# Float16 pairs for the float32r pairs, and the first graph layer's input transposed by a DMA

## The chip, the cores and the metric

One core of one Trainium2 chip. The metric is the device time of one launch in microseconds (us); the kernel before has a median of 1538.97 us in 3 runs (1538.31 to 1539.6). The profile is of one execution of the same program.

## The reference, cut to what matters

```python
# x: (128, 64, 384); adj: (128, 64, 64), about a quarter of it nonzero; D = 384, 12 heads of 32
h = max(layernorm(x), 0)                                  # eps 1e-5
q, k, v = heads(h @ Wq + bq), heads(h @ Wk + bk), heads(h @ Wv + bv)
s = q @ k.T / sqrt(32) + beta * adj;  s = where(adj > 0, s, -9e15)
x = x + softmax(s) @ v                                    # attention inside each graph of 64 nodes
h = max(layernorm(x), 0)
for r in range(2):                                        # two graph layers, the stages "E" and "F"
    a = softmax(h @ h.T / sqrt(384)) * adj
    a = a / (sum(a) + 1e-10)
    hl, hs, hr = h @ Wl[r].T + bl[r], h @ Ws[r].T + bs[r], h @ Wr[r].T + br[r]
    c = (a * upper) @ hl + diag(a) * hs + (a * lower) @ hr
    h = relu(layernorm(c, eps=1e-12) * ln_w[r] + ln_b[r])
out = x + h
```

## The kernel before, in words

The 128 graphs are worked on in 32 units of 4 graphs: 256 rows, in two tiles (T = 2) of 128 rows, each of two graphs. Each engine runs `body(i)` for i = -1 to 34, written out at both ends and a hardware loop between. In one body unit i is in the attention stage, unit i-1 (`uE`) in the first graph layer, unit i-2 (`uF`) in the second, and unit i-3 (`uO`) in the last normalization. The order on every engine is the order of the text in its `body`; engines meet only at semaphores.

Matrix products keep about float32's precision with pairs: a value is split in a high part and a rest, and three products (rest by high, high by rest, high by high) are added in one PSUM bank. Queries, keys, values and probabilities are already float16 pairs (`scores`, L440; `attend`, L462). The weights, the inputs `hT` of the projections, the attention matrices of the graph layers (`a_half`, `a_masked`) and the weighted values (`d_half`) are float32r pairs.

TensorE's order in a body: `project` (L368, QK: 54 matmuls of 256 columns), 6 float32 transposes of `z1` (TE), 6 of `c_E` (TF), `dense` for V (18 of 384 columns), `similarity` for E and for F (L392, L393), `scores` (S, 72 of 64 columns), `weigh` for F with its attention flip (DF, AF: 54 of 384 columns), transposes of the probabilities (P, L451) and of the next unit's `x_ln` (TA), `weigh` for E (DE), `context` for F (CF, L420, 12 of 384 columns), AE, the rest of DE, `attend` (O, 72 of 33 columns), `context` for E (CE). `FILLS` lists this order of PSUM fills; banks are given out in turn from it, and `wait_bank` makes a fill wait for the last reader of its bank.

The first graph layer's input is made like this: VectorE finishes the statistics of `x_res` (`norm_stats("1")`, at the end of its body), GpSimd makes `rstd` and `shift`, ScalarE writes `z1` (`norm_apply`, L543, two passes), TensorE transposes it (L360), ScalarE writes the rectified high part (`relu_hi`, L550) and VectorE the rest (`relu_lo`, L844). `similarity` writes the high-by-high product and the cross terms side by side in one bank; ScalarE copies the first (L569) and VectorE adds the second (L855).

VectorE's body begins with `query_key_lo` for bank 0 (L949), and goes on with bank 1, the last normalization of uO (L962, L967), bank 2, `relu_lo`, the output sum (L978), the mask and `v_lo` (L983, L987, L990), the similarity softmax of E and of F, the score sums (L934), and so on to the statistics of `x_res` and of `c_E` (L827).

SyncE issues all DMAs from one queue, in order, each after its waits. In a body: qx (waits `q_lo` 3, `q_hi` 3; L308), the output (waits `out_ready`, which L978 raises; L318), `x_old <- x_mid` (L323), then, after this one's landing (`x1_moved`, L327), `x_mid <- x_res` (L328), then after its landing (`x1_aged`, L332) `x_res <- x`, then `adj_F`, `adj_E`, `adj0` and, after TA, `x_ln` (L346):

```python
if live(u - 1):
    sp.wait_ge(sem["x1_aged"], due("x1_aged", u - 1))
    sp.dma_start(x1_old[:, :, :], x1_mid[:, :, :]).then_inc(sem["x1_moved"], 16)
if live(u):
    if live(u - 1):
        sp.wait_ge(sem["x1_moved"], due("x1_moved", u - 1))
    sp.wait_ge(sem["x1"], due("x1", u))
    sp.dma_start(x1_mid[:, :, :], x_res[:, :, :]).then_inc(sem["x1_aged"], 16)
```

Of the kernel before, what the change touches and what calls it, by code (L numbers as in the profile page):

```python
# [27 lines left out]
F32R = mybir.dt.float32r  # L28
# [19 lines left out]
LN_EPS = (1e-5, 1e-5, 1e-12, 1e-12)  # L48
MASKED = -9000000000000000.0

# [4 lines left out]
def wround(r, which):  # L55
# [9 lines left out]
    [("QK", k) for k in range(3)] + [("TE", 0), ("TE", 1)]  # L65
# [7 lines left out]
for _g, _k in FILLS:  # L73
# [3 lines left out]
       "TE": 1, "UE": 1, "DE": 1, "AE": 1, "CE": 1,  # L77
# [3 lines left out]
def banks():  # L81
# [17 lines left out]
    "qx_moved": 16 * HC, "x1_aged": 16, "x1_moved": 16, "stored": 16,  # L99

    "z0": 2, "z1": 2, "zE": 2, "q_hi": 6, "tA_hi": 2, "tA_full": 2, "tE_hi": 2, "tF_hi": 3, "tF_full": 3, "v_hi": 2,
    "u_hhE": 2, "u_hhF": 2, "expE": 1, "expF": 1, "d_hiE": 4, "d_hiF": 4,
    "a_hiE": 1, "a_hiF": 1, "exp0": 2, "p_hi": 8,

    "q_lo": 6, "tE_lo": 2, "v_lo": 2, "a_loE": 1, "a_loF": 1, "d_fullE": 4, "d_fullF": 4, "hsE": 2, "hsF": 2,
    "u_sumE": 2, "u_sumF": 2, "u_maxE": 1, "u_maxF": 1, "u_subE": 1, "u_subF": 1,
# [14 lines left out]
def build(nc, x, adj, weights, cols, rows, biases, beta, out):  # L121
    U = x.shape[0] // UG
    ctx = ExitStack()
    with ctx:
# [3 lines left out]

        w_hi = sb("w_hi", [P, 9, C, D], F32R)
        w_lo = sb("w_lo", [P, 9, C, D], F32R)  # L130
# [14 lines left out]
        hT = {s: sb(f"hT_{s}", [P, C, 2, UN], F32R) for s in "AEF"}  # L145
# [57 lines left out]
        bias_in = ctx.enter_context(nc.semaphore("bias_in"))  # L203
        w_hi_done = ctx.enter_context(nc.semaphore("w_hi_done"))
# [3 lines left out]
        dve_const = ctx.enter_context(nc.semaphore("dve_const"))  # L208

# [30 lines left out]
        def last_read(g, k):  # L240

            return {
                "QK": ("q_lo", 2 * k + 2), "V": ("v_lo", k + 1), "S": ("s_sum", k + 1),
                "P": ("p_lo", 2 * k + 2), "O": ("o_ready", k + 1), "TF": ("tF_hi", 2 + k),
                "TE": ("tE_lo", k + 1), "TA": ("tA_hi", k + 1),
                "U" + g[1:]: ("u_sum" + g[1:], 2), "A" + g[1:]: ("a_lo" + g[1:], 1),
                "D" + g[1:]: (("hs" + g[1:], k // 3 + 1) if k % 3 == 1
                              else ("d_full" + g[1:], 2 * (k // 3) + (k % 3) // 2 + 1)),
                "C" + g[1:]: ("c_ready" + g[1:], k + 1),
            }[g]  # L250
# [17 lines left out]
        def _(sp):  # L268
# [29 lines left out]
            def body(i):  # L298
# [25 lines left out]
                if live(u):  # L324
# [3 lines left out]
                    sp.dma_start(x1_mid[:, :, :], x_res[:, :, :]).then_inc(sem["x1_aged"], 16)  # L328
                if live(u + 1) and live(u):
                    sp.wait_ge(sem["x1_aged"], due("x1_aged", u))  # L330
                    sp.wait_ge(sem["z1"], due("z1", u))
# [21 lines left out]
        def _(pe):  # L353
# [19 lines left out]
            def dense(out_ap, w, h_, t):  # L373

                n = 0
                for c in range(C):
                    for hh, wh in ((1, w_hi), (0, w_lo), (0, w_hi)):
                        last = nc.tensor.matmul(out_ap, h_[:, c, hh, t * P:(t + 1) * P], wh[:, w, c, :],  # L378
# [4 lines left out]
            def similarity(i, g, stage_):  # L383
                wait_bank(pe, i, g, 0)
                h_ = hT[stage_]
                for t in range(T):
                    tile = slice(t * P, (t + 1) * P)
                    both = ps(g, 0)[:, t * 2 * P:(t + 1) * 2 * P]
                    cross = ps(g, 0)[:, t * 2 * P + P:(t + 1) * 2 * P]
                    for c in range(C):  # L390

                        nc.tensor.matmul(both, h_[:, c, 0, tile], h_[:, c, :, tile], start=(c == 0), stop=False)  # L392
                        last = nc.tensor.matmul(cross, h_[:, c, 1, tile], h_[:, c, 0, tile], start=False, stop=(c == C - 1))  # L393
                last.then_inc(filled[g], 1)

            def weigh(i, g, stage_, r, t):
                for which in range(3):
                    wait_bank(pe, i, g, 3 * t + which)
                    dense(ps(g, 3 * t + which)[:, 0:D], wround(r, which), hT[stage_], t)\
# [67 lines left out]
            def body(i):  # L467
# [18 lines left out]
                if live(u0):  # L486
                    for t in range(T):
                        wait_bank(pe, i, "V", t)
                        dense(ps("V", t)[:, 0:D], WV, hT["A"], t).then_inc(filled["V"], 1)
# [38 lines left out]
        def _(act):  # L528
            def split_weights(which):

                for n in which:
                    act.wait_ge(w_in[n], 16 * C)
                    for c in range(C):
                        nc.scalar.copy(w_hi[:, n, c, :], w_landing[n][c]).then_inc(w_hi_done, 1)
# [11 lines left out]
            def relu_hi(g, stage_, u, hi_name):  # L546

                for b, chunks in enumerate(((0, 1), (2,))):
                    act.wait_ge(filled[g], nth(g, u, b))
                    nc.scalar.activation(hT[stage_][:, chunks[0]:chunks[-1] + 1, 0, :],  # L550
                                         ps(g, b)[:, 0:len(chunks) * UN].rearrange("p (c n) -> p c n", n=UN),
                                         ACT.Relu).then_inc(sem[hi_name], 1)
# [10 lines left out]
            def similarity_hi(g, stage_, u):  # L563

                act.wait_ge(filled[g], nth(g, u, 0))
                v = ps(g, 0)[:, :].rearrange("p (t x j) -> p t x j", t=T, x=2)
                for gr in range(G):
                    own = slice(gr * N, (gr + 1) * N)
                    nc.scalar.copy(u_s[stage_][own, :, :], v[own, :, 0, own]).then_inc(sem["u_hh" + stage_], 1)  # L569
# [24 lines left out]
            def body(i):  # L594
# [3 lines left out]
                if live(uE):  # L598
                    norm_apply("1", uE, z1, x_res, "z1")
# [6 lines left out]
                if live(uE):  # L606
                    relu_hi("TE", "E", uE, "tE_hi")
# [22 lines left out]
                if live(uE):  # L630
                    similarity_hi("UE", "E", uE)
                if live(uF):
                    similarity_hi("UF", "F", uF)
# [33 lines left out]
                if is_first(i + 1):  # L667
                    split_weights(range(3, 6))
                    act.wait_ge(const_in, 48)
# [9 lines left out]
        def _(pool):  # L679
# [46 lines left out]
            def weigh_lo(stage_, u, t):  # L726

                for side in range(2):
                    pool.wait_ge(sem["d_hi" + stage_], due("d_hi" + stage_, u, 2 * t + side + 1))
                    nc.gpsimd.tensor_tensor(d_half[:, t, side, 1, :], d_full[:, side, :],  # L730
                                            d_half[:, t, side, 0, :].bitcast(F32), ALU.subtract)\
# [8 lines left out]
            def mask(stage_, u):  # L740
# [3 lines left out]
                src = a_half[:, :, :, :].rearrange("p x t i -> p (x t) i").bitcast(F32)  # L744
# [5 lines left out]
            def body(i):  # L750
                u0, uE, uF = i, i - 1, i - 2
                if live(uF):
                    for c in range(C):
# [3 lines left out]
                                                hT["F"][:, c, 0, :].bitcast(F32), ALU.subtract).then_inc(sem["tF_lo"], 1)  # L757
# [18 lines left out]
                if live(i + 1):  # L776
                    for b, span in enumerate((slice(0, 2), slice(2, 3))):
# [3 lines left out]
                                                hT["A"][:, span, 0, :].bitcast(F32), ALU.subtract)\  # L781
                            .then_inc(sem["tA_lo"], 1)
                if is_first(i + 1):
                    zero_fill()
                    pool.wait_ge(const_in, 48)
# [20 lines left out]
        def _(dve):  # L806
            def split_weights(which):

                for n in which:
                    for c in range(C):  # L810
                        dve.wait_ge(w_hi_done, C * n + c + 1)
                        nc.vector.tensor_tensor(w_lo[:, n, c, :], w_landing[n][c], w_hi[:, n, c, :].bitcast(F32),  # L812
                                                ALU.subtract).then_inc(w_lo_done, 1)

            for half in range(2):
                nc.vector.memset(v_half[half][:, :, :, HD:VC], 1.0 - half)
# [22 lines left out]
            def relu_lo(g, stage_, u, hi_name, lo_name):  # L839

                for b, chunks in enumerate(((0, 1), (2,))):
                    dve.wait_ge(sem[hi_name], due(hi_name, u, b + 1))
                    span = slice(chunks[0], chunks[-1] + 1)
                    nc.vector.scalar_tensor_tensor(hT[stage_][:, span, 1, :],  # L844
                                                   ps(g, b)[:, 0:len(chunks) * UN].rearrange("p (c n) -> p c n", n=UN), 0.0,
                                                   hT[stage_][:, span, 0, :].bitcast(F32), ALU.max, ALU.subtract)\
                        .then_inc(sem[lo_name], 1)
# [241 lines left out]
```

## Time and profile before

| what | value |
|---|---|
| median of the runs | 1538.97 us |
| span of the profiled execution, first to last instruction | 1535.8 us |
| median of the runs less that span | 3.2 us |
| TensorE busy | 94% |
| VectorE busy | 87% |
| GpSimd busy | 61% |
| ScalarE busy | 50% |
| mean granted clock of TensorE | 0.983 |

The page gives no device time for the profiled execution itself, only its span; sums below are made against the span. Starts of rows are in us from the span's start. A busy TensorE in it means that a matmul was under way, and matmuls overlap, so the distance between the starts of two groups is a better price than the durations. A granted clock of 1.00 is 2.4 GHz, 0.50 is 1.2 GHz. One body in the steady part takes 45.67 us; the rows further down are of one such body, from 594 us to 641 us.

### The profile page before, as it was taken

The page shows a single profiled execution, that of the slowest core. Times are in us where ns is not written, and L with a number is a line of the kernel's source. Part 1 is how long each engine was busy: PE and PEld are TensorE (multiplying, and loading weights), DVE is VectorE, ACT ScalarE, POOL GpSimd, SP SyncE. Part 2 cuts the span into 40 slices and gives each one's busy share as a digit, 9 for nine tenths or more (in the row PEclk, how much of TensorE's full clock was granted, in tenths as well). Part 3 has the DMA queues.
Part 4 walks back from the last instruction along what each step waited for, and adds up shares of the span by engine and source line. Part 5 has one row for each costly group of instructions (what it writes and reads, how often), then busy time and mean ns, then how long its engine had stood idle before and what let it go on. Part 6 is the DMA issues. An engine that isn't in the chain of part 4 may idle for free.

```text
span 1535.8 us, 37888 instructions
## 1 busy us (share of the span) xinstructions
PE 1443.6 (94%) x12992; PEld 1393.9 (91%) x12992; DVE 1338.8 (87%) x3326; ACT 769.6 (50%) x1692; POOL 941.2 (61%) x1011
## 2 busy tenths in 40 slices
PE   4799999999999999999999999999999999999984
PEld 3799999999999999999999999999999999999984
DVE  5778999988989988899988899988898998899864
ACT  4545545545545544544554554554554554554431
POOL 3356666556666565666565666665666655666643
PEclk9799999999999999999999999999999999999988
DMA  7211112222112222112222111222211222210100
GB/s 235 59 50 55 37 58 68 68 58 66 40 40 68 68 59 67 41 42 63 68 68 58 51 38 58 68 68 58 58 33 56 68 68 58 67 43 29 56 34 31
DMA packets 174991, 91.41 MB, mean 60 GB/s; under 512 B 138480, under 2 KB 166512, under 8 KB 174832
## 3 DMA queue, kind: packets, MB, share of 16 engines
q1 hardware_dynamic: 174960, 91.00, 20.4%
q8 instruction: 19, 0.31, 0.1%
q14 instruction: 12, 0.10, 0.0%
HBM read 40.64 MB, written 12.58 MB: 35 GB/s over the span
## 4 chain that ended last, share of the span: by engine, by line
PE 46%; DVE 25%; issue 14%; ACT 7%; POOL 4%; DVEq 1%; SPq 1%; DMA 1%; POOLq 0%; ACTq 0%
PE bank L378 16%; PE bank L368 14%; PE bank L420 9%; DVE s L934 4%; PE bank L462 4%; POOL hT_F L756 3%; DVE d_full L912 3%; PE bank L392 3%; ACT px_hi L656 2%; DVE s_max L940 2%; DVE den_F L875 2%; DVE stats L827 2%; DVE c_F L912 2%; DVE px_lo L1029 1%; ACT hT_full L619 1%
## 5 line engine op out<-in xcount | busy, mean ns | idle before, releaser
L378 PE MATMUL bank<-w_hi,hT_E 128*128 128x384 f32 x1152 | 321.1, 347 | 18.9 <-DVE px_lo L1029 17.2
L378 PE MATMUL bank<-w_hi,hT_F 128*128 128x384 f32 x1152 | 313.2, 344 | 0.0
L730 POOL TENSOR_TENSOR d_half<-d_full,d_half 128x384 fp32r<-128x384 f32 x256 | 258.9, 1027 | 60.5 <-ACT d_half L560 58.4
L560 ACT CAST d_half<-d_full 128x384 fp32r<-128x384 f32 x256 | 128.2, 514 | 234.1 <-DVE d_full L912 229.4
L378 PEld LDWEIGHTS bank<-w_hi,hT_E 128*128 128x128 f32 x1152 | 211.9, 189 | 35.6 <-DVE px_lo L1029 26.7
L378 PEld LDWEIGHTS bank<-w_hi,hT_F 128*128 128x128 f32 x1152 | 212.1, 189 | 0.0
L368 PE MATMUL bank<-hT_A,w_hi 128*128 128x256 f32 x1152 | 211.7, 287 | 0.0
L378 PE MATMUL bank<-w_lo,hT_F 128*128 128x384 f32 x576 | 195.6, 340 | 0.0
L378 PE MATMUL bank<-w_lo,hT_E 128*128 128x384 f32 x576 | 195.4, 339 | 0.0
L368 PEld LDWEIGHTS bank<-hT_A,w_hi 128*128 128x128 f32 x1152 | 181.4, 193 | 0.0
L756 POOL TENSOR_TENSOR hT_F<-hT_full,hT_F 128x256 fp32r<-128x256 f32 x96 | 98.4, 1039 | 126.4 <-ACT hT_F L621 126.4
L737 POOL TENSOR_TENSOR s<-s,s_max 128x768 f32<-128x768 f32 x64 | 94.5, 1476 | 127.5 <-DVE s_max L940 127.5
L368 PE MATMUL bank<-hT_A,w_lo 128*128 128x256 f32 x576 | 165.7, 288 | 5.7 <-POOL hT_A L780 5.7
L583 ACT ACTIVATE s<-s 128x768 f32<-128x768 f32 x64 | 54.1, 847 | 201.9 <-POOL s L737 201.9
L912 DVE TENSOR_TENSOR d_full<-bank,bias_rows 128x384 f32<-128x384 f32 x256 | 140.3, 548 | 13.9 <-PE bank L378 10.8
L420 PE MATMUL bank<-d_half,a_masked 128*128 128x384 f32 x768 | 147.5, 339 | 2.6 <-POOL d_half L730 1.2
L1029 DVE TENSOR_TENSOR px_lo<-bank,px_hi 64x384 f16<-64x384 f32 x256 | 141.9, 554 | 7.1
L420 PEld LDWEIGHTS bank<-d_half,a_masked 128*128 128x128 f32 x768 | 132.7, 188 | 3.6 <-issue 2.6
L656 ACT CAST px_hi<-bank 64x384 f16<-64x384 f32 x256 | 121.0, 473 | 5.5
L591 ACT ACTIVATE q_both<-bank,param_cols 128x256 f16<-128x256 f32 x96 | 41.4, 465 | 158.0 <-PE bank L368 158.0
L368 PEld LDWEIGHTS bank<-hT_A,w_lo 128*128 128x128 f32 x576 | 111.3, 193 | 6.2 <-DVE w_lo L812 5.9
L378 PEld LDWEIGHTS bank<-w_lo,hT_F 128*128 128x128 f32 x576 | 109.2, 190 | 0.0
(151 smaller groups left out, 3811.7 us busy)
## 6 DMA issues: line engine op xcount, KB each, us to landing
x_ln<-x SPq DMA_DIRECT2D x32, 384.0 KB, 3.1
x_res<-x SPq DMA_DIRECT2D x32, 384.0 KB, 3.2
qx_both<-q_both SPq DMA_DIRECT2D x128, 96.0 KB, 2.3
x_mid<-x_res SPq DMA_DIRECT2D x32, 384.0 KB, 2.7
x_old<-x_mid SPq DMA_DIRECT2D x32, 384.0 KB, 2.9
out<-c_F SPq DMA_DIRECT2D x32, 384.0 KB, 2.5
adj<-adj SPq DMA_DIRECT2D x64, 64.0 KB, 2.5
adj_E<-adj SPq DMA_DIRECT2D x32, 64.0 KB, 2.9
```

The source lines that it names most:

```text
L368: last = nc.tensor.matmul(out_ap, wh[:, w, c, m * P:(m + 1) * P], h_[:, c, hh, node0:node0 + nodes], start=(n == 0), stop=(n == 3 * C - 1))
L378: last = nc.tensor.matmul(out_ap, h_[:, c, hh, t * P:(t + 1) * P], wh[:, w, c, :], start=(n == 0), stop=(n == 3 * C - 1))
L420: last = nc.tensor.matmul(ps(g, t)[:, 0:D], a_masked[:, side, ah, t, :], d_half[:, t, side, dh, :], start=(n == 0), stop=(n == 5))
L462: last = nc.tensor.matmul(ps("O", t)[:, h * VC:(h + 1) * VC], px[ph][:, t, h, :, :].rearrange("p g q -> p (g q)"), v_half[vh][:, t, h, :], ...
L560: nc.scalar.copy(d_half[:, t, side, 0, :], d_full[:, side, :])\
L656: nc.scalar.copy(px[0][own, t, 2 * BP * b:2 * BP * (b + 1), g, :], ps("P", n)[own, 0:BP * P].rearrange("p (h q) -> p h q", q=N))\
L730: nc.gpsimd.tensor_tensor(d_half[:, t, side, 1, :], d_full[:, side, :], d_half[:, t, side, 0, :].bitcast(F32), ALU.subtract)\
L737: nc.gpsimd.tensor_tensor(rows_of, rows_of, s_max[:, t, :].unsqueeze(2).to_broadcast([P, PAIRS * G, N]), ALU.subtract).then_inc(sem["s_sub ...
L756: nc.gpsimd.tensor_tensor(hT["F"][:, c, 1, :], hT_full[:, c, :], hT["F"][:, c, 0, :].bitcast(F32), ALU.subtract).then_inc(sem["tF_lo"], 1)
L912: nc.vector.tensor_tensor(dst, ps(g, 3 * t + which)[:, 0:D], bias_rows[:, 3 * r + which, :], ALU.add)\
L934: nc.vector.scalar_tensor_tensor(s[:, t, BP * b:BP * (b + 1), :], ps("S", 2 * t + b)[:, 0:BP * P].rearrange("p (a k) -> p a k", a=BP), flo ...
L1029: nc.vector.tensor_tensor(px[1][at], ps("P", n)[own, 0:BP * P].rearrange("p (h q) -> p h q", q=N), px[0][at], ALU.subtract).then_inc(sem[" ...
```

## The change: what it does

Every float32r tensor becomes float16, so weights, `hT`, `a_half`, `a_masked` and `d_half` are float16 pairs of half the bytes. Weights, biases and the columns of parameters are scaled by 16, and the epsilons, the score factor and the ones column of v with them. For the first graph layer ScalarE writes the rectified high part (float16) and the full value in natural layout (`norm_relu_1`), VectorE the rest (`relu_lo_1`), and one DMA from SyncE's queue transposes the 128x1536 float16 block into `hT_E`. TensorE's TE transposes and their two bank fills go away. `similarity` adds all three products in the same 128 columns, so that VectorE's addition (L855) goes away too.

```diff
 FILLS = (
-    [("QK", k) for k in range(3)] + [("TE", 0), ("TE", 1)]
+    [("QK", k) for k in range(3)]
...
-        w_hi = sb("w_hi", [P, 9, C, D], F32R)
-        w_lo = sb("w_lo", [P, 9, C, D], F32R)
+        w_hi = sb("w_hi", [P, 9, C, D], F16)
+        w_lo = sb("w_lo", [P, 9, C, D], F16)
...
-        hT = {s: sb(f"hT_{s}", [P, C, 2, UN], F32R) for s in "AEF"}
+        hT = {s: sb(f"hT_{s}", [P, C, 2, UN], F16) for s in "AF"}
+        hT_E = sb("hT_E", [P, T, 2, C, P], F16)
+        z1_half = sb("z1_half", [P, T, 2, D], F16)
...
-        a_half = sb("a_half", [P, 2, T, P], F32R)
-        a_masked = sb("a_masked", [P, 2, 2, T, P], F32R)
-        d_half = sb("d_half", [P, T, 2, 2, D], F32R)
+        a_half = sb("a_half", [P, 2, T, P], F16)
+        a_masked = sb("a_masked", [P, 2, 2, T, P], F16)
+        d_half = sb("d_half", [P, T, 2, 2, D], F16)
```

On SyncE, between the issue of `x_mid` and that of `x_res`:

```diff
                     sp.dma_start(x1_mid[:, :, :], x_res[:, :, :]).then_inc(sem["x1_aged"], 16)
+                if live(u):
+                    if live(u - 1):
+                        sp.wait_ge(filled["DE"], nth("DE", u - 1, 5))
+                    sp.wait_ge(sem["z1_hi"], due("z1_hi", u))
+                    sp.wait_ge(sem["z1_lo"], due("z1_lo", u))
+                    sp.nop(nofuse=True)
+                    sp.dma_start_transpose(hT_E[:, :, :, :, :].rearrange("p t x c n -> p (t x c) n"),
+                                           z1_half[:, :, :, :].rearrange("p t x d -> p (t x d)"))\
+                      .then_inc(sem["hE_turned"], 16)
```

In `similarity`, on TensorE:

```diff
-                    both = ps(g, 0)[:, t * 2 * P:(t + 1) * 2 * P]
-                    cross = ps(g, 0)[:, t * 2 * P + P:(t + 1) * 2 * P]
+                    n = 0
                     for c in range(C):
-                        nc.tensor.matmul(both, h_[:, c, 0, tile], h_[:, c, :, tile], start=(c == 0), stop=False)
-                        last = nc.tensor.matmul(cross, h_[:, c, 1, tile], h_[:, c, 0, tile], start=False, stop=(c == C - 1))
+                        for left, right in ((0, 0), (0, 1), (1, 0)):
+                            last = nc.tensor.matmul(ps(g, 0)[:, tile], h_tile(stage_, c, left, t), h_tile(stage_, c, right, t),
+                                                    start=(n == 0), stop=(n == 3 * C - 1))
+                            n += 1
```

In TensorE's body:

```diff
-                if live(uE):
-                    pe.wait_ge(sem["z1"], due("z1", uE))
-                    transposes(i, "TE", "E", z1, uE)
...
-                    pe.wait_ge(sem["tE_lo"], due("tE_lo", uE))
+                    pe.wait_ge(sem["hE_turned"], due("hE_turned", uE))
                     similarity(i, "UE", "E")
```

On ScalarE, in the place of `norm_apply("1")` (the call of `relu_hi` after bank 2 is gone):

```diff
+            def norm_relu_1(u):
+                act.wait_ge(sem["shift1"], due("shift1", u))
+                act.wait_ge(sem["rstd1"], due("rstd1", u))
+                if live(u - 1):
+                    act.wait_ge(sem["hE_turned"], due("hE_turned", u - 1))
+                    act.wait_ge(sem["z1_lo"], due("z1_lo", u - 1))
+                for t in range(T):
+                    for dst, name in ((z1_half[:, t, 0, :], "z1_hi"), (z1[:, t, :], "z1_full")):
+                        nc.scalar.activation(dst, x_res[:, t, :], ACT.Relu, bias=shift["1"][:, t:t + 1],
+                                             scale=rstd["1"][:, t:t + 1]).then_inc(sem[name], 1)
```

On VectorE, right behind `query_key_lo(u0, 0)` (the call of `relu_lo` after bank 2 is gone):

```diff
+            def relu_lo_1(u):
+                for t in range(T):
+                    dve.wait_ge(sem["z1_hi"], due("z1_hi", u, t + 1))
+                    dve.wait_ge(sem["z1_full"], due("z1_full", u, t + 1))
+                    nc.vector.tensor_tensor(z1_half[:, t, 1, :], z1[:, t, :], z1_half[:, t, 0, :], ALU.subtract)\
+                        .then_inc(sem["z1_lo"], 1)
```

Once, near the start, GpSimd multiplies the parameter columns and the bias rows by 16 (`cols_scaled`, `bias_scaled`), and ScalarE and VectorE wait for that.

## Rows read from the trace of the kernel before

**Rows 1.** Timeline of DVE, one steady body: start us, us, instructions, idle before.

```profile
595.19 0.88 DVE L949 SCALAR_TENSOR_TENSOR q_both<-bank,param_cols,q_both 128x256 f16<-128x256 f32 x2 [0.28 <-issue]
...
600.26 1.01 DVE L844 SCALAR_TENSOR_TENSOR hT_E<-bank,hT_E 128x512 fp32r<-128x512 f32 x2
601.20 1.01 DVE L978 SCALAR_TENSOR_TENSOR c_F<-c_F,x_old 128x384 f32<-128x384 f32 x2
602.13 0.28 DVE L983 TENSOR_SCALAR madd<-adj 128x256 f32<-128x256 f32 x1
...
604.19 0.61 DVE L855 TENSOR_TENSOR u_E<-bank,u_E 64x128 f32<-64x128 f32 x2 [0.21 <-ACT u_E L569]
...
606.03 0.61 DVE L855 TENSOR_TENSOR u_F<-bank,u_F 64x128 f32<-64x128 f32 x2 [0.58 <-ACT u_F L569]
...
640.86 0.88 DVE L949 SCALAR_TENSOR_TENSOR q_both<-bank,param_cols,q_both 128x256 f16<-128x256 f32 x2 [0.28 <-issue]
```

**Rows 2.** Stretch of one body: us, busy of PE, PEld, DVE, ACT, POOL, granted clock, DMA share.

```profile
594.40:640.10 45.70, 44.58 (x409) 43.10 (x408) 41.38 (x105) 23.61 (x52) 29.26 (x32) 1.00 0.20 57
```

**Rows 3.** The chain that ended last, between 600 and 700 us: start, us, what.

```profile
628.21 4.74 PE bank L378 x27
...
636.95 6.49 PE bank L368 x54
```

**Rows 4.** Timeline of PE in that body: start, us, instructions.

```profile
597.61 0.82 PE L360 MATMUL bank<-ident,z 128*128 128x128 f32 x6
598.26 0.82 PE L360 MATMUL bank<-ident,c_E 128*128 128x128 f32 x6
...
602.09 0.28 PE L392 MATMUL bank<-hT_E 128*128 128x256 f32 x1
...
603.83 0.38 PE L392 MATMUL bank<-hT_F 128*128 128x256 f32 x1 [0.25 <-POOL hT_F L756]
...
605.26 0.20 PE L440 MATMUL bank<-k_hi,qx_both 128*128 128x64 f16 x1
...
607.37 0.42 PE L378 MATMUL bank<-w_hi,hT_F 128*128 128x384 f32 x1
```

**Rows 5.** Timeline of SyncE's queue in that body.

```profile
602.39 0.42 SPq L318 DMA_DIRECT2D out<-c_F  x1
602.95 0.55 SPq L323 DMA_DIRECT2D x_old<-x_mid  x1
605.93 0.53 SPq L328 DMA_DIRECT2D x_mid<-x_res  x1
```

**Rows 6.** Timeline of ACT in that body: the normalization of x_res.

```profile
594.51 1.31 ACT L543 ACTIVATE z<-x_res,shift,rstd 128x384 f32<-128x384 f32 x2 [0.18 <-POOL shift L717]
```

**Rows 7.** Stretches of 5 us near the start: us, PE busy, granted clock, DMA share.

```profile
35.00:40.00 5.00, 0.00 (x0) 0.60 0.49 143
40.00:45.00 5.00, 4.10 (x18) 0.50 0.00 0
...
50.00:55.00 5.00, 5.00 (x32) 0.69 0.00 0
```

**Rows 8.** Timeline of PE: transposes of the probabilities, near the start and in that body.

```profile
40.25 2.82 PE L451 MATMUL bank<-ident,s 128*128 128x128 f32 x12 [7.34 <-ACT s L583]
...
617.57 1.47 PE L451 MATMUL bank<-ident,s 128*128 128x128 f32 x12
```

**Rows 9.** DMA issues of the page: KB each, us from issue to landing.

```profile
qx_both<-q_both SPq DMA_DIRECT2D x128, 96.0 KB, 2.3
x_mid<-x_res SPq DMA_DIRECT2D x32, 384.0 KB, 2.7
```

**Rows 10.** SyncE's queue, the four qx transfers of that body.

```profile
597.18 2.78 SPq L308 DMA_DIRECT2D qx_both<-q_both  x4
```

**Rows 11.** The first line of the page.

```profile
span 1535.8 us, 37888 instructions
```

**Rows 12.** The page's DMA queue line: packets, MB, share of 16 engines over the span.

```profile
q1 hardware_dynamic: 174960, 91.00, 20.4%
```

More of the change, by code:

```diff
@@ L98 @@
     "x_in": 16, "xres_in": 16, "adj0_in": 32, "adjE_in": 16, "adjF_in": 16,
[L99 to L102 removed]
+    "qx_moved": 16 * HC, "x1_aged": 16, "x1_moved": 16, "stored": 16, "hE_turned": 16,
+    "z0": 2, "z1_hi": 2, "z1_full": 2, "zE": 2, "q_hi": 6, "tA_hi": 2, "tA_full": 2, "tF_hi": 3, "tF_full": 3, "v_hi": 2,
+    "u_inE": 2, "u_inF": 2, "expE": 1, "expF": 1, "d_hiE": 4, "d_hiF": 4,
     "a_hiE": 1, "a_hiF": 1, "exp0": 2, "p_hi": 8,
[L105 to L106 removed]
+    "q_lo": 6, "z1_lo": 2, "v_lo": 2, "a_loE": 1, "a_loF": 1, "d_fullE": 4, "d_fullF": 4, "hsE": 2, "hsF": 2,
+    "u_maxE": 1, "u_maxF": 1, "u_subE": 1, "u_subF": 1,
     "esumE": 1, "esumF": 1, "easumE": 1, "easumF": 1, "denE": 1, "denF": 1, "rdenE": 1, "rdenF": 1,
@@ L208, in build, with h_tile @@
         dve_const = ctx.enter_context(nc.semaphore("dve_const"))
+        def h_tile(stage_, c, half, t):
+            if stage_ == "E":
+                return hT_E[:, t, half, c, :]
+            return hT[stage_][:, c, half, t * P:(t + 1) * P]
         def live(u):
@@ L371, in project, with dense @@
                 return last
-            def dense(out_ap, w, h_, t):
+            def dense(out_ap, w, stage_, t):
                 n = 0
@@ L377, in dense @@
                     for hh, wh in ((1, w_hi), (0, w_lo), (0, w_hi)):
-                        last = nc.tensor.matmul(out_ap, h_[:, c, hh, t * P:(t + 1) * P], wh[:, w, c, :],
+                        last = nc.tensor.matmul(out_ap, h_tile(stage_, c, hh, t), wh[:, w, c, :],
                                                 start=(n == 0), stop=(n == 3 * C - 1))
@@ L398, in weigh @@
                     wait_bank(pe, i, g, 3 * t + which)
-                    dense(ps(g, 3 * t + which)[:, 0:D], wround(r, which), hT[stage_], t)\
+                    dense(ps(g, 3 * t + which)[:, 0:D], wround(r, which), stage_, t)\
                         .then_inc(filled[g], 1)
@@ L598, in body @@
                 if live(uE):
-                    norm_apply("1", uE, z1, x_res, "z1")
+                    norm_relu_1(uE)
                 if live(u0):
@@ L837, in norm_stats, with similarity_softmax_1 @@
                         .then_inc(sem["neg_mean" + which], 1)
[L839 to L847, printed above, removed]
-            def similarity_softmax_1(g, stage_, u):
-                dve.wait_ge(sem["u_hh" + stage_], due("u_hh" + stage_, u))
-                v = ps(g, 0)[:, :].rearrange("p (t x j) -> p t x j", t=T, x=2)
-                for gr in range(G):
-                    own = slice(gr * N, (gr + 1) * N)
-                    nc.vector.tensor_tensor(u_s[stage_][own, :, :], v[own, :, 1, own], u_s[stage_][own, :, :], ALU.add)\
-                        .then_inc(sem["u_sum" + stage_], 1)
-                dve.wait_ge(sem["u_sum" + stage_], due("u_sum" + stage_, u))
+            def relu_lo_1(u):
[4 more added lines that the diff above has]
+                        .then_inc(sem["z1_lo"], 1)
+            def similarity_softmax_1(stage_, u):
+                dve.wait_ge(sem["u_in" + stage_], due("u_in" + stage_, u))
                 nc.vector.tensor_reduce(u_max[stage_][:, :], u_s[stage_][:, :, :], AX_X, ALU.max)\
```

77 lines of the change are left out of this document (39 added, 38 removed).

## The prediction

> **What bounds the kernel now.** I first cut one body out of the steady part. It begins with VectorE's first query step at 595.19 us and ends with the same step at 640.86, so it lasts 45.67 us [rows 1]. Of a stretch of that length TensorE is busy 44.58 us and VectorE 41.38, at full clock (1.00, that is 2.4 GHz) [rows 2]. So TensorE is the bound, and VectorE has little to spare: whatever shortens TensorE by more than some 3 us stops paying. The chain of waits agrees, its longest pieces being TensorE's groups [rows 3]. Then I read the timelines of the four engines between QK and the similarity, because the change puts a new link there, and SyncE's queue, because the link lies in it.
>
> The reader is to see this order of events [rows 1, 4, 5]: TensorE starts the similarity of E at 602.09. VectorE ends L978, the output sum, at about 602.1, and only then may SyncE issue the output (602.39), then `x_old` (602.95), and, one landing later, `x_mid` (605.93, over at 606.46). The change puts the DMA that TensorE's similarity needs **behind** these.
>
> **The gain on TensorE, part by part.** Float32r: 54 matmuls of 256 columns take 6.49 us, 120 ns each, and 27 of 384 columns 4.74 us, 176 ns each [rows 3]. Columns alone at 2.4 GHz are 107 and 160 ns, so float32r already runs one column a cycle, with 13 to 16 ns on top. Float16: 72 matmuls of 64 columns go from 605.26 to 607.37 [rows 4], 29.3 ns each, 2.6 over their 26.7. No float16 matmul of over 64 columns is in the trace. Bounds for the saving: nothing, or all of the excess; I take 2.6 ns as the excess, the nearest row. Then:
> - QK: 54 x 11 ns = 0.6 us. V, DF, DE, CF and CE: 150 matmuls of 384 columns x 13 ns = 1.95 us.
> - TE goes: 597.61 to 598.26, 0.65 us.
> - The similarities: E takes some 1.45 us now (602.09 to its last, F likewise from 603.83 to 605.26, 1.43). After, 18 float16 matmuls of 128 columns at 53.3 + 2.6 = 56 ns are 1.0 us each: 0.9 us for both.
>
> In all 4.1 us of 45.67. Were nothing else moved, VectorE would be the next bound, as worked out under the second rival.
>
> **VectorE and ScalarE.** VectorE loses the two L855 pairs, 0.61 us each [rows 1], and L844 (1.01 us as a pair, 0.94 in distance); it gains two 128x384 subtractions, which I price like the two of L978, 0.94. ScalarE's two passes of 1.31 us [rows 6] become four, 2.6 us, ahead of bank 1's high parts. So `z1_full` of the second tile comes 1.3 us later than z does now, and VectorE, which now wants it in its second place, waits: I put 0.85 us more on the stretch from its first query step to the output sum, which was 6.95 us (595.19 to 602.14) and becomes 7.8. ScalarE itself is busy 23.61 us of a body, so its extra work costs only through that place. Casts, subtractions and masks keep their element counts; float16 operands there I price at no change (the cover is slack on ScalarE and GpSimd; on GpSimd, 29.26 us busy, half the cost would show in the tail between L1029 and the statistics, where it is late). The factors of 16 replace constants, and their two multiplications come once: 1 to 3 us, hidden in the fill or not. SyncE's later loads (x_res, adj, x_ln) slide by the new link but are wanted over 10 us later.
>
> **The new link.** The DMA waits, by SyncE's order, for the output sum, for `x_old` to land and for `x_mid`'s issue: 606.46 - 602.14 = 4.3 us after the output sum [rows 1, 5]. Its wait for z1_hi and z1_lo is over long before. Then comes its own time D. While it runs, TensorE stands before the similarity of E, and behind it stand UF, the scores and everything else; VectorE has 1.9 us of work left (602.13 to 604.0) and then stands too. Nothing can go ahead, as both orders are fixed. So the body is a ring, starting when the block has landed:
> - the similarity of E, 1.0 us, and 0.7 us to VectorE's start, as from its end to 604.19 now: 1.7 us;
> - VectorE from there to the next first query step: 640.86 - 604.19 = 36.67, less 1.22 (L855) and less the 0.58 wait for F at 606.03: 34.9 us;
> - to the output sum 7.8 us, in SyncE's queue 4.3 us, and D.
>
> That is 48.7 + D, and already over 45.67 with D at nothing. In this ring TensorE is not late: from the landing it needs some 30 us to the next QK, and VectorE 36.6.
>
> **The clock.** TensorE then idles from the end of V to the landing, by the ring some 8 to 11 us. Near the start it idled 7.34 us before 40.25; the granted clock fell to 0.60 on the mean and then stood at 0.50, and 12 transposes took 2.82 us where they take 1.47 in the steady body [rows 7, 8]. It came back between 50 and 55 us, under dense matmuls. I expect 1.2 GHz in each body from the landing through both similarities and at least part of the scores. E's end is then 1.0 us later, F's 2.0 us, and the first two score banks about 1 us more; what VectorE waits for among these adds 2.4 us. Bounds: 0 and 4. So the body is 51.1 + D.
>
> **D.** No transposing DMA is in the trace. From below: the plain copy of the same 384 KB, `x_mid`, 2.7 us [rows 9]. Nearest for chopped pieces: the four qx DMAs are 384 KB in runs of 128 bytes; they take 2.78 us to issue and the last lands 2.3 us after its issue, about 4.4 to 5.1 us in all [rows 9, 10]. From above: 20.4% of 16 engines over 1535.8 us for 174960 packets is 28.7 ns of an engine for a packet [rows 11, 12]; runs of 128 bytes would be 3072 packets, 5.5 us, and runs of 32 bytes 12288 packets, 22 us. I take 6.5 us, a little above the chopped copies, since a transposed write is the finer pattern. The trace thus leaves D between 2.7 and 22.
>
> The Trainium skill ("Advanced Engine Details and Errata", X-Bar Transpose) says that transposing DMAs on this chip are as fast as regular ones. By that rule D would be that of `x_mid`, the body 53.8 us, and the whole some 1790 us; no row here shows it.
>
> **The sum.** The body becomes 51.1 + 6.5 = 57.6 us, 11.9 more. Units 3 to 31 pay it in full: 29 x 11.9 = 345 us. Units 1, 2 and 32 lack a part of the chain, 9 us each, 27. Fill and drain give back some 5 us by shorter matmuls. 1535.8 + 345 + 27 - 5 = 1903 us of span; the median of the runs lies 3.2 us above the span, so **1906 us**.
>
> **Rivals.**
> - *A cheap transpose, no clock lost* (D = 2.7, clock term 0): body 51.4, 29 x 5.7 + 15 - 5 = 176 more: 1715 us. For it: the same bytes between the same memories land in 2.7 us. Against: TensorE's idling of 8 us, with the clock rows. Chance 0.2.
> - *The transpose is hidden and TensorE's gain comes through.* It decides at one point: the block must have landed when TensorE is through with V, about 601. Then VectorE bounds: 41.38 us busy less 1.22, and 3 us left of the 4.3 in which it now stands between and before its steps, 43.2 us a body; 32 x -2.45 = -78: 1461 us. Against: the issue alone is at 606.5 in today's timing. It would need SyncE to pass its waits in another order than the text's. Chance 0.04, and 0.01 that losses and gains meet at no change.
> - *The transpose moves small pieces*, D = 22: body 73.1, 29 x 27.4 + 75 - 5 = 865 more: 2404 us. For it: qx shows that chopped runs already cost more than plain ones, and rows of a 2-byte transpose are scattered. Chance 0.12. The Trainium skill ("VectorE: DVE Perf Modes", The three transpose paths) gives 1309 ns for one 128x128 block by DMA; twelve of them one after another would be 15.7 us, an estimate from that page, and the whole some 2200 us.
>
> **How the numbers follow.** My forecast has 0.63, the other cases 0.2, 0.04, 0.01 and 0.12. The range reaches down to the cheap transpose less a little (1695) and up to a D of 16 (body 67.1: 29 x 21.4 + 60 - 5 = 676 more, 2215). Faster by over 0.2%, which is about what a measurement here can tell from no change: 0.04. Within it: 0.01. Slower: 0.95.
>
> **What would show it.** In the changed profile: the transposing DMA's issue follows `x_mid`'s by about 0.1 us; TensorE's longest wait is the one before the similarity of E, 8 to 12 us in each of 32 bodies, released by that DMA; VectorE waits nearly as long before its softmax of E; the clock falls to 0.5 in each body. L368's groups take about 5.9 us and L378's 4.4 us at full clock. I am wrong if TensorE still runs through from V to the similarity, if the issue comes before the output's, or if D is far off 6.5.

## The result and the profile after

The changed kernel takes 1787.97 us (1785.4 to 1788.56, 4 runs) against 1539.12 in the same comparison: ratio 1.1615, 95% interval 1.1598 to 1.1631. The forecast was 1906 us, in a range of 1695 to 2215. So the change costs 249 us.

The page of the changed kernel, its first lines and one of its DMA issues, and then the new DMA from the view of all issues (us from issue to landing last):

```profile
span 1786.8 us, 38276 instructions
...
PE 1402.5 (78%) x13184; PEld 1000.7 (56%) x13184; DVE 1315.0 (74%) x3198; ACT 785.0 (44%) x1692; POOL 883.3 (49%) x1013
...
x_mid<-x_res SPq DMA_DIRECT2D x32, 384.0 KB, 2.9
```

```profile
hT_E<-z_half SPq DMA_TRANSPOSE x32, 3.5
```

TensorE (1443.6 us before), VectorE (1338.8) and GpSimd (941.2) have less work than before, ScalarE has 15 us more, and the span is 251 us longer. So the loss is not work but waiting. Who stood for whom, from the view of waits (engine, what waited, for what: total us, times, longest):

```profile
POOL ea_E L743 <- ACT u_E L595: 378.8, 32, 12.7
ACT u_E L591 <- PE bank L412: 275.6, 32, 9.6
DVE u_max_E L876 <- ACT u_E L591: 262.3, 32, 10.4
...
PE bank L412 <- DMA hT_E<-z_half: 226.0, 32, 8.6
...
PEld bank L412 <- DMA hT_E<-z_half: 39.3, 5, 9.0
```

These lines are one wait, told by four engines. It begins with TensorE's for the transposing DMA: 226.0 us before the matmuls, 7.1 us on the mean in each of 32 bodies (6.1 to 7.8 in the loop). The 39.3 us before weight loads are five of the same waits, told a second time by the weight loads, and don't add to it. ScalarE waits for TensorE, VectorE for ScalarE, GpSimd for ScalarE again.

SyncE's queue in one body shows why the DMA is late; compare [rows 5]:

```profile
643.40 0.42 SPq L331 DMA_DIRECT2D out<-c_F  x1
643.96 0.54 SPq L336 DMA_DIRECT2D x_old<-x_mid  x1
646.96 0.52 SPq L341 DMA_DIRECT2D x_mid<-x_res  x1
647.74 1.53 SPq L348 DMA_TRANSPOSE hT_E<-z_half  x1
650.02 0.40 SPq L354 DMA_DIRECT2D x_res<-x  x1
```

In the next body the block's rest is ready at 691.6 us, when VectorE's second subtraction ends, but the transpose is issued at 700.92: 9.3 us later, behind the qx issues, an output (which waits for VectorE's output sum), the copy to `x_old`, that copy's landing and `x_mid`. The chain that ended last, in that body, runs straight through the queue:

```profile
695.47 0.94 DVE c_F L997 x2
...
696.59 0.42 SPq L331
...
697.15 2.89 DMA x_old<-x_mid
...
700.14 0.52 SPq L341
...
700.92 3.52 DMA hT_E<-z_half
...
704.56 0.29 PE bank L412
```

VectorE's rows for the same place, to set beside [rows 1]:

```profile
642.20 1.02 DVE L997 SCALAR_TENSOR_TENSOR c_F<-c_F,x_old 128x384 f32<-128x384 f32 x2
...
654.09 0.29 DVE L876 TENSOR_REDUCE u_max_E<-u_E 128x2 f32<-128x128 f32 x1 [7.32 <-ACT u_E L591]
...
688.96 0.88 DVE L967 SCALAR_TENSOR_TENSOR q_both<-bank,param_cols,q_both 128x256 f16<-128x256 f32 x2 [0.28 <-issue]
```

The mean body, from the 27 output issues of the hardware loop (first at 158.3, last at 1559.0 us, 26 distances), is 53.9 us; the kernel before has 45.7 by the same rows (145.4 to 1333.3). All mean bodies below are taken so.

### The profile page after: what moved, and what is told of

Same layout as the page of the kernel before. It is cut to its first block, busy times and chain, and to the rows that moved or that the text cites. A ratio compares the mean times of both kernels' runs of the same rounds, so it can differ in the third digit from the quotient of the medians.

```text
span 1786.8 us, 38276 instructions
## 1 busy us (share of the span) xinstructions
PE 1402.5 (78%) x13184; PEld 1000.7 (56%) x13184; DVE 1315.0 (74%) x3198; ACT 785.0 (44%) x1692; POOL 883.3 (49%) x1013
## 4 chain that ended last, share of the span: by engine, by line
DVE 22%; PE 20%; issue 18%; POOL 12%; DMA 12%; ACT 10%; SPq 3%; DVEq 1%; ACTq 0%; POOLq 0%
PE bank L412 7%; PE bank L400 7%; DMA hT_E<-z_half 6%; POOL d_half L750 5%; DMA x_old<-x_mid 5%; ACT px_hi L676 4%; POOL a_masked L766 4%; PE bank L441 3%; DVE stats L853 2%; PE bank L461 2%; DVE d_full L930 2%; DVE s L952 2%; DVE k_lo L967 2%; ACT z L573 2%; DVE c_F L997 2%
## 5 line engine op out<-in xcount | busy, mean ns | idle before, releaser
L400 PE MATMUL bank<-w_hi,hT_E 128*128 128x384 f16 x1152 | 298.1, 328 | 18.4 <-DVE px_lo L1049 16.7
L400 PE MATMUL bank<-w_hi,hT_F 128*128 128x384 f16 x1152 | 292.7, 327 | 0.0
L750 POOL TENSOR_TENSOR d_half<-d_full,d_half 128x384 f16<-128x384 f32 x256 | 234.2, 926 | 88.7 <-ACT d_half L582 88.0
L412 PE MATMUL bank<-hT_E 128*128 128x128 f16 x576 | 67.2, 312 | 226.0 <-DMA hT_E<-z_half 226.0
L582 ACT CAST d_half<-d_full 128x384 f16<-128x384 f32 x256 | 127.8, 512 | 234.2 <-DVE d_full L930 230.0
L390 PE MATMUL bank<-hT_A,w_hi 128*128 128x256 f16 x1152 | 194.5, 276 | 0.0
L400 PE MATMUL bank<-w_lo,hT_F 128*128 128x384 f16 x576 | 188.5, 327 | 0.0
L400 PE MATMUL bank<-w_lo,hT_E 128*128 128x384 f16 x576 | 188.4, 327 | 0.0
L390 PE MATMUL bank<-hT_A,w_lo 128*128 128x256 f16 x576 | 159.1, 276 | 6.0 <-POOL hT_A L804 6.0
L441 PE MATMUL bank<-d_half,a_masked 128*128 128x384 f16 x768 | 140.7, 326 | 21.5 <-POOL d_half L750 18.2
L400 PEld LDWEIGHTS bank<-w_hi,hT_F 128*128 128x128 f16 x1152 | 113.2, 98 | 71.2 <-issue 1.2
L605 ACT ACTIVATE s<-s 128x768 f32<-128x768 f32 x64 | 53.9, 843 | 200.8 <-POOL s L757 200.8
```

Source lines behind the costliest of these rows:

```text
L390: last = nc.tensor.matmul(out_ap, wh[:, w, c, m * P:(m + 1) * P], h_[:, c, hh, node0:node0 + nodes], start=(n == 0), stop=(n == 3 * C - 1))
L400: last = nc.tensor.matmul(out_ap, h_tile(stage_, c, hh, t), wh[:, w, c, :], start=(n == 0), stop=(n == 3 * C - 1))
L412: last = nc.tensor.matmul(ps(g, 0)[:, tile], h_tile(stage_, c, left, t), h_tile(stage_, c, right, t), start=(n == 0), stop=(n == 3 * C - 1))
L441: last = nc.tensor.matmul(ps(g, t)[:, 0:D], a_masked[:, side, ah, t, :], d_half[:, t, side, dh, :], start=(n == 0), stop=(n == 5))
L582: nc.scalar.copy(d_half[:, t, side, 0, :], d_full[:, side, :])\
```

## The experiments

Theory: the transpose sits on a ring that runs from its landing through TensorE, VectorE and SyncE's queue to the next one, and nearly all of the loss comes from where it stands in the queue. (The *ring* is the prediction's: each landing starts work that ends in the next issue, so the time round it is the length of a body.) Rivals: float16 itself costs; the transpose is slow or disturbs others wherever it stands; the added passes on ScalarE and VectorE are the cost.

### f16_only: half of the change

Float16 everywhere and the three-product similarity stay; TE, `relu_hi` and `relu_lo` come back, the DMA goes.

```diff
-                    pe.wait_ge(sem["hE_turned"], due("hE_turned", uE))
+                    pe.wait_ge(sem["tE_lo"], due("tE_lo", uE))
...
-                    norm_relu_1(uE)
+                    norm_apply("1", uE, z1, x_res, "z1")
```

> Float16 pairs as in the change, the three-product similarity too, but the first graph layer's input is transposed by TensorE as before (two bank fills, relu on ScalarE and the rest on VectorE). Theory (the float16 half is a gain, the whole loss comes with the DMA's place in the ring): TensorE saves some 3.5 us of a body, VectorE (41.4 us busy, 1.2 less now) becomes the bound, body 43.5 to 44.5 us against 45.67, about 1490 us. Rival (float16 operands cost on GpSimd, VectorE or ScalarE, or the clock falls without any DMA): over 1550 us. Float16 matmuls of 384 columns: 163 ns apart.

Measured: 1469.62 us (1460.62 to 1472.16, 5 runs), ratio 0.9551 (0.9535 to 0.9567), mean body 43.5 us. Float16 with the new similarity is a gain, of 70 us, more than the 49 expected. The profile is of the fastest of the five (1460.62; the other four are 1469.52 to 1472.16). In one of its bodies VectorE is busy 40.67 us of 43.42, TensorE 41.35 (us, busy of PE, PEld, DVE, ACT, POOL, granted clock, DMA share, GB/s):

```profile
618.93:662.35 43.42, 41.35 (x422) 29.20 (x420) 40.67 (x101) 23.36 (x52) 26.63 (x31) 1.00 0.21 60
```

### turn_first, turn_after_qx, turn_after_out: one move in SyncE's queue

The block with the waits and the transposing DMA is moved, and nothing else is changed. For turn_first:

```diff
             def body(i):
+                u = i - 1
+                if live(u):
+                    if live(u - 1):
+                        sp.wait_ge(filled["DE"], nth("DE", u - 1, 5))
+                    sp.wait_ge(sem["z1_hi"], due("z1_hi", u))
+                    sp.wait_ge(sem["z1_lo"], due("z1_lo", u))
+                    sp.nop(nofuse=True)
+                    sp.dma_start_transpose(hT_E[:, :, :, :, :].rearrange("p t x c n -> p (t x c) n"),
...
                 if live(i):
                     sp.wait_ge(sem["q_lo"], due("q_lo", i, 3))
```

> The changed kernel with only one thing moved: the transposing DMA and its waits stand first in SyncE's body, ahead of qx, output, x_old and x_mid. Theory: it is then issued when z1_lo is done, some 2.7 us after VectorE's first query step instead of 12, lands 3.5 us later, before TensorE is through with V, and the wait before the similarity of E falls from 7 us to under 0.5. Body 43.5 to 45 us, about 1490 us, full clock. Rival (the transpose is slow or disturbs other work wherever it stands, or the longer ScalarE and VectorE work ahead of it is the cost): over 1600 us.

> The changed kernel with the transposing DMA behind the four qx issues and ahead of the output. Theory: it is issued some 6 us after VectorE's first query step (2.7 with the DMA first, 8.3 behind the output, 12 in the change) and lands 1.5 to 2 us after TensorE is through with V; body 45.3 to 46.5 us, 1525 to 1565 us. Rival (a step by what is covered: already hidden here): 1496 us as with the DMA first.

> The changed kernel with the transposing DMA between the output's issue and that of x_old, so that it waits for the output sum but not for the landing of x_old. Theory: it is issued 3.6 to 3.9 us earlier in the body and the body is shorter by that, 49.5 us instead of 53.2, about 1670 us. Rival (the place in the queue does not matter, or something else of the ring binds right behind): over 1740 us.

| place of the DMA | issued after VectorE's first query step | TensorE's wait for it, by body | mean body | median of the runs | ratio to before (interval) |
|---|---|---|---|---|---|
| first | 2.7 us | none | 44.3 us | 1496.15 | 0.9723 (0.9707 to 0.9739) |
| behind qx | 6.4 us | 0.3 or 2.0 us | 46.2 us | 1557.05 | 1.012 (1.0104 to 1.0137) |
| behind the output | 8.4 us | 2.5 to 4.1 us | 49.2 us | 1648.04 | 1.0712 (1.0694 to 1.0731) |
| behind x_mid (the change) | 12.0 us | 6.1 to 7.8 us | 53.9 us | 1787.97 | 1.1615 (1.1598 to 1.1631) |

turn_first and turn_after_qx came out as expected; turn_after_out is 22 us faster than its expected time. The waits differ from body to body with the clock, which decides when TensorE is through with V. The four kernels differ in that place alone, and 292 us lie between the first and the last, more than the whole loss. In turn_first the queue and TensorE read:

```profile
628.93 1.46 SPq L319 DMA_TRANSPOSE hT_E<-z_half  x1
630.66 2.80 SPq L331 DMA_DIRECT2D qx_both<-q_both  x4
633.86 0.44 SPq L341 DMA_DIRECT2D out<-c_F  x1
```

```profile
630.25 0.87 PE L383 MATMUL bank<-ident,c_E 128*128 128x128 f32 x6 [2.05 <-ACT c_E L562]
633.88 1.17 PE L413 MATMUL bank<-hT_E 128*128 128x128 f16 x18
```

The DMA lands 3.2 us after its issue here, at about 632.1; TensorE is through with V at 633.9, and the similarity starts with no wait in its row. So TensorE never waits in the loop for the same DMA of the same size, once it is issued when its data is ready. A slow or disturbing transpose is ruled out as the cause. From the first place to the second the body grows by 1.9 us for 3.7 us of delay, the rest being cover. From there on it grows by 1.0 us more than the issue slips (3.0 for 2.0, 4.6 for 3.6). Two things that the traces show are in this excess: the DMA takes 3.5 us to landing in the two later places and 3.2 in the two earlier, and the granted clock, 1.00 in 26 of 27 bodies of turn_first, is below it in most bodies of turn_after_out and in every one of the change. How the excess divides between them is not shown for each step.

### turn_twice and first_twice: the transpose's own time doubled

```diff
                       .then_inc(sem["hE_turned"], 16)
+                    sp.wait_ge(sem["hE_turned"], due("hE_turned", u, 16))
+                    sp.nop(nofuse=True)
+                    sp.dma_start_transpose(hT_E[:, :, :, :, :].rearrange("p t x c n -> p (t x c) n"),
+                                           z1_half[:, :, :, :].rearrange("p t x d -> p (t x d)"))\
+                      .then_inc(sem["hE_turned"], 16)
```

> The changed kernel with the transpose issued twice, the second after the first has landed; TensorE waits for both. Theory (the transpose's own time is on the ring in full): each body longer by its time to landing and the issue, 3.5 to 4.0 us, about 1905 us. Rival (part of it is covered by other work): under 1850 us.

> The DMA first in SyncE's body, and issued twice, the second after the first has landed. Theory: of the added 3.7 us some 1 to 2 are covered by TensorE's V, and qx slides by the same 3.7 us; body 46.3 to 47.5 us, 1565 to 1600 us, that is less than the 103 us that the same doubling cost in the changed kernel. Rival (the transpose is fully on the path here too): 1600 us or more.

turn_twice: 1890.76 us (1888.45 to 1891.48), ratio 1.228 (1.2259 to 1.23), mean body 57.0: 3.2 us more, 103 us in all. The second issue comes 3.59 us after the first, so the doubling is on the ring in full. It comes to a little less than expected because the second transpose lands sooner after its issue than the first, as in this body:

```profile
797.12 3.52 DMA hT_E<-z_half
...
800.71 3.24 DMA hT_E<-z_half
```

The landing thus moves by 3.59 us less 0.28, that is 3.3. first_twice: 1559.33 us (1558.98 to 1559.77), ratio 1.0133 (1.0116 to 1.015), mean body 46.2: the same doubling costs 63 us there, 1.9 us a body, part of it being covered; somewhat less than expected.

### filled_wait: the clock alone

```diff
+                    if live(u0):
+                        wait_bank(pe, i, "UE", 0)
+                        for n in range(34):
+                            nc.tensor.matmul(ps("UE", 0)[:, 0:D], h_tile("A", n % C, 0, 0), w_hi[:, WV, n % C, :],
+                                             start=True, stop=True)
                     pe.wait_ge(sem["hE_turned"], due("hE_turned", uE))
```

> The changed kernel with 34 extra float16 matmuls of 384 columns (about 5.5 us at full clock) issued by TensorE behind V, into the bank that the similarity of E overwrites, so that TensorE works through most of its wait for the DMA. They compute nothing that is used. Theory (the clock's fall costs part of each body): the granted clock stays at 1.00 through both similarities and the scores, VectorE's softmax of E starts 1.0 us sooner after the landing and the scores 1.5 to 2; body 51.5 to 52.2 us instead of 53.2, 1735 to 1760 us. Rival (the clock costs nothing that counts): 1785 us or, if the extra matmuls run late, more.

Measured: 1748.5 us (1746.98 to 1749.83), ratio 1.1364 (1.1345 to 1.1383), mean body 52.5. Work that nobody uses makes the kernel 39 us faster. First the changed kernel's granted clock (the first number behind the five engines) from the landing on, then the same with the wait filled:

```profile
651.30:653.90 2.60, 2.52 (x24) 2.52 (x25) 0.00 (x0) 0.36 (x2) 0.00 (x0) 0.50 0.41 138
```

```profile
637.80:641.90 4.10, 4.04 (x106) 4.04 (x107) 1.79 (x6) 1.66 (x6) 0.63 (x2) 1.00 0.28 92
```

And the similarity of E, 18 matmuls, in both, with the wait before it:

```profile
651.38 2.10 PE L412 MATMUL bank<-hT_E 128*128 128x128 f16 x18 [6.11 <-DMA hT_E<-z_half]
```

```profile
637.86 1.18 PE L412 MATMUL bank<-hT_E 128*128 128x128 f16 x18 [1.15 <-DMA hT_E<-z_half]
```

Filling the wait gives back 1.4 us a body. That is not the clock's whole part, because the clock did not stay at 1.00 in every body, though that had been expected. Two bodies of filled_wait, from output to output:

```profile
576.31:629.96 53.65, 48.21 (x442) 33.72 (x440) 40.83 (x100) 24.12 (x53) 27.52 (x33) 0.94 0.21 56
629.96:681.82 51.86, 47.19 (x454) 32.44 (x453) 40.68 (x100) 24.06 (x53) 26.53 (x31) 1.00 0.21 58
```

Of 27 bodies 15 have a granted clock of 1.00, and all but the last of these take 51.8 to 51.9 us; the other 12 have 0.94 to 0.97 and take 52.6 to 54.3. In the changed kernel all 27 have 0.87 to 0.96 and take 53.0 to 54.4. A body at full clock throughout thus takes 51.85 us, and the clock's part of the 53.9 is about 2.0 us.

### pool_rest and one_pass: what remains with the DMA first

turn_first is 27 us slower than f16_only. VectorE waits in its second place there, so I first gave its subtraction to GpSimd (TensorE still doesn't wait for the DMA):

```diff
+                if live(uE):
+                    relu_lo_1(uE)
                 if live(uF):
                     for c in range(C):
                         pool.wait_ge(sem["tF_hi"], due("tF_hi", uF, c + 1))
```

> The DMA first in SyncE's body, and the float16 rest of the first graph layer's input made by GpSimd instead of VectorE. Theory (with the DMA covered, VectorE and what it waits for bound the body, and its two subtractions with the waits before them are 1.6 us of it): body 43.0 to 43.6 us instead of 44.3, 1455 to 1475 us, level with or below the float16-only kernel. Rival (ScalarE's longer passes ahead of the query steps bind): 1490 us or more.

The theory failed and its rival held: 1494.67 us (1494.04 to 1496.69), ratio 0.9716 (0.97 to 0.9733), mean body 44.4, no better. VectorE merely waits longer, 1.86 us before bank 1, and for ScalarE:

```profile
627.97 0.48 DVE L970 SCALAR_TENSOR_TENSOR q_both<-bank,param_cols,q_both 128x256 f16<-128x256 f32 x1 [1.86 <-ACT k_hi L614]
```

ScalarE's rows show four passes in a row ahead of bank 1:

```profile
624.72 0.71 ACT L574 ACTIVATE z_half<-x_res,shift,rstd 128x384 f16<-128x384 f32 x1 [0.55 <-POOL shift L738]
625.33 0.69 ACT L574 ACTIVATE z<-x_res,shift,rstd 128x384 f32<-128x384 f32 x1
625.93 0.69 ACT L574 ACTIVATE z_half<-x_res,shift,rstd 128x384 f16<-128x384 f32 x1
626.53 0.69 ACT L574 ACTIVATE z<-x_res,shift,rstd 128x384 f32<-128x384 f32 x1
627.13 0.45 ACT L614 ACTIVATE q_both<-bank,param_cols 128x256 f16<-128x256 f32 x1
```

So one_pass leaves two of them out, those that write the full value. GpSimd subtracts the high part from `x_res` in its place, so this kernel does not compute the reference; it only shows what the two passes cost.

```diff
-                    for dst, name in ((z1_half[:, t, 0, :], "z1_hi"), (z1[:, t, :], "z1_full")):
+                    for dst, name in ((z1_half[:, t, 0, :], "z1_hi"),):
```

> pool_rest with ScalarE's two passes for the full value left out; GpSimd subtracts the high part from x_res instead, so the rest half of the pair is not the reference's. Theory (with the DMA first and VectorE's subtraction gone, ScalarE's four passes ahead of bank 1's high parts and of the c_E normalization bind the body): ScalarE is through 1.2 us sooner and the body is shorter by 1.0 to 1.2 us, 43.2 to 43.4 instead of 44.4, 1455 to 1465 us, where the float16-only kernel (43.5) also lies. Rival (ScalarE is not it): 1490 us or more.

1466.66 us (1466.22 to 1468.58), ratio 0.954 (0.9524 to 0.9556), mean body 43.4, just above the expected time and level with f16_only. What the DMA's form keeps losing once it is well placed is ScalarE's doubled work: 1.0 us a body, 28 us. This is measured with GpSimd subtracting; that turn_first loses its 27 us to the same passes is concluded from it.

The whole then adds up: 1469.6 us with float16 and no transposing DMA, 27 us put down to ScalarE's passes, and 292 us for the DMA's place in the queue.

### f16_old_sum: what bounds the float16 kernel

f16_only with the two-part similarity of the kernel before, so that VectorE adds the cross terms again.

```diff
+                    nc.vector.tensor_tensor(u_s[stage_][own, :, :], v[own, :, 1, own], u_s[stage_][own, :, :], ALU.add)\
+                        .then_inc(sem["u_sum" + stage_], 1)
```

> f16_only with the similarity of the kernel before: high-by-high and cross terms side by side in one bank, added by VectorE (two additions of 0.61 us in each stage's pair). Theory (the float16 kernel is bound by VectorE, not by TensorE, so that what the change saved on VectorE counts as much as float16 itself): body 44.5 to 44.8 us instead of 43.5, 1500 to 1512 us. Rival (TensorE or GpSimd binds, and VectorE's additions lie in its waits): under 1485 us.

1500.05 us (1499.23 to 1500.84), ratio 0.9754 (0.9738 to 0.977), mean body 44.7. Of f16_only's gain of 70 us, 30 come with the similarity's new form, and 38 with the float16 operands. TensorE has no part in the 30: from the start of F's similarity to the first score matmul it takes 0.99 us with the old form and 1.01 with the new. The body is 1.2 us longer, just what VectorE's additions cost (two pairs of 0.61 us [rows 1]). So VectorE's work counts in full in the float16 kernel, as the theory had it, and the rival, under 1485 us, is out.

## Why the prediction was right, and where its sizes were off

The direction, the place and the mechanism hold, and the direction did not hang on the transpose's own time: without it and without the clock the ring was put at 48.7 us, over the 45.67 of before. The ring of the prediction, with two measured ones beside it: the changed kernel's (landing at 651.3, next landing at 704.4) and one of filled_wait at full clock (landing at 637.8, next at 689.7):

| step | predicted | the change | filled_wait, clock 1.00 |
|---|---|---|---|
| landing to VectorE's softmax of E | 1.7 | 2.8 (651.26 to 654.09) | 1.8 |
| VectorE to its next first query step | 34.9 | 34.9 (to 688.96) | 34.5 |
| to the output sum | 7.8 | 7.5 (to 696.41) | 7.5 |
| SyncE's queue to the transpose's issue | 4.3 | 4.5 (to 700.92) | 4.5 |
| the transpose, D | 6.5 | 3.5 | 3.5 |
| the clock | 2.4 | in the steps above | none |
| body | 57.6 | 53.2; mean of all 53.9 | 51.9 |

The changed kernel's body shown is one of its shortest. In the others the second step takes up to 35.8 us, and in some the third takes 7.9 to 8.1.

- **The term that was mis-sized is D.** "I take 6.5 us, a little above the chopped copies": it measured 3.5 in every body (3.5 to 3.7), 3.0 less, which over 29 bodies is 87 of the 118 us by which the forecast was high. By the prediction's own sign (D far off 6.5) this is where it was wrong. Of the row bounds the lower, the plain copy of the same bytes (2.7 before, 2.9 after), was much the nearer. The rule of the Trainium skill ("Advanced Engine Details and Errata", X-Bar Transpose), that transposing DMAs are as fast as regular ones, came nearer than my choice: 3.5 us against 2.9 for the plain copy, and 1790 us by that rule against 1788. That last match is luck: D was 0.8 us too low in that sum, and the clock and the rest of the ring together were as much too high. The estimate of 15.7 us, twelve times the one-block figure of the Trainium skill ("VectorE: DVE Perf Modes", The three transpose paths), does not hold for one DMA of many blocks: twelve took 3.5 us.
- **The clock** was put at 2.4 us a body and costs about 2.0 (53.9 against the 51.85 at full clock), of which the filled wait gives back 1.4. So it was 0.4 us too high. The similarity of E did slow as expected (2.10 against 1.18 us), and the first step of the ring is 1.0 us longer for it. How long the clock stays down differs: from the landing at 651.3 until some 2.7 us later, but in the body before, from the landing at 597.3 for 5.3 us, into the scores.
- **The rest of the ring**, 48.7 us, measured 48.3 at full clock. With D and the clock these are 3.8 us a body; the mean body is 3.7 below the forecast, 108 us over 29 bodies. The remaining 10 us of the error lie at the two ends and are not taken apart.
- **TensorE's wait** was forecast as 8 to 12 us and is 5.4 to 8.7 (mean 7.1). A D that is 3.0 us shorter accounts for most of that, and where V runs at half the clock, as in the body shown, it ends later and the wait is shorter too.
- **Float16's gain** was sized well where it could be seen: 27 matmuls of 384 columns take 4.39 us at full clock (4.4 expected, 4.74 before [rows 3]), and 54 of 256 start 109 ns apart. What I costed at nothing on GpSimd was a small gain: the pass that makes `d_half`'s rest takes 926 ns on the mean instead of 1027.
- **ScalarE's four passes** were costed only by the wait of VectorE's first steps (0.85 us). pool_rest and one_pass show about that size, 1.0 us, but on ScalarE's own order: it is late for bank 1, whoever subtracts. That its lateness for c_E has a part in this is argued and not measured apart.
- **The rivals.** The cheap transpose was half true: D was near its price, and a body at full clock takes 51.85 us where it said 51.4, but the clock did cost. The hidden transpose is what turn_first makes, by just the reordering that the rival named as its condition; it then takes 1496 us, not 1461, for ScalarE's sake. Small pieces are refuted.

Open stays how far the 38 us of the float16 operands belong to TensorE and how far to GpSimd's shorter passes.

## What to carry to other kernels

When a step moves to a DMA, ask first behind which waits the issue stands: a queue that issues in order gives it the latest of all waits ahead of it, and here that alone was worth 292 us, with a transfer that took 3.5. Split a change that does several things: float16 and the new similarity gained 4.5% (the operands alone 2.5%), and with the transpose put on the ring the whole lost 16%. Before you take what a cure gives back for the whole of the ill, look whether it worked in every body: the filled wait gave back 1.4 us and the fallen clock cost 2.0. An engine with slack can still be late: ScalarE was busy half of the time (52% in turn_first), and two more passes at one place of its order cost 1 us a body.

## What the runs showed of the hardware that I had not expected

- The transpose holds SyncE's queue for 1.5 us where a plain DMA takes 0.4 to 0.5, so whatever is issued behind it slips by a microsecond more.
- The same transposing DMA lands 3.2 us after its issue when it stands first or behind qx, and 3.5 behind the output or `x_mid`; issued a second time at once it takes 3.2 again. Why is not shown.
- The clock fell after a short idle stretch too: in the changed kernel TensorE stood only 2.04 us between QK and the transposes of c_E, and V then ran at half the clock in this body, so that its matmuls start 0.32 us apart at first and 0.16 at the end. In turn_first the same idle of 2.05 us, with no long idle later in the body, left V at full speed, and 26 of its 27 bodies have a granted clock of 1.00.

```profile
639.80 1.00 PE L382 MATMUL bank<-ident,c_E 128*128 128x128 f32 x6 [2.04 <-ACT c_E L561]
640.59 0.53 PE L400 MATMUL bank<-w_hi,hT_A 128*128 128x384 f16 x1
640.91 0.53 PE L400 MATMUL bank<-w_lo,hT_A 128*128 128x384 f16 x1
...
644.95 0.33 PE L400 MATMUL bank<-w_hi,hT_A 128*128 128x384 f16 x1
```

In filled_wait two waits of the same length, each behind the unused matmuls, ended differently. After the first the clock stayed at 1.00; after the second it fell to 0.50 within 1 us of the matmuls' start, and the similarity is longer:

```profile
532.35 1.18 PE L412 MATMUL bank<-hT_E 128*128 128x128 f16 x18 [2.16 <-DMA hT_E<-z_half]
584.23 1.41 PE L412 MATMUL bank<-hT_E 128*128 128x128 f16 x18 [2.20 <-DMA hT_E<-z_half]
```

So the length of one idle stretch does not tell by itself what the clock will do.
